# Global attention of a four-layer block: two of every 16 row-maximum units go to ScalarE and GpSimd, and the rows of maxima are carried by DMA

## The diff under test

Of a row's 16 units, the two of key block 0 of heads 0 and 1 are no longer reduced by VectorE. They are computed as a pair into the score banks pS, in turn with the score pairs. ScalarE copies the pair into SBUF (`copy_pair`), GpSimd folds it from 2 x 512 to 2 x 128 columns by subtracting, clamping and adding (`fold`), and VectorE takes the maximum of what is left with one reduction for each row. There is one buffer for the copied pair. The other 14 units of a row are placed 5, 3, 3 and 3 to a key tile, 56 + 20 units ahead of the scores, and the pair of a row is placed in the key tile with five units, six rows ahead of the scores. The maxima of a row are no longer turned by TensorE and copied by ScalarE: VectorE transposes blocks of 32 x 32 (`turn`), and the SyncE queue carries them to DRAM and from there into the query stack. The loads of the later groups' stacks are cut into four pieces between these transfers.

The core of the diff:

```diff
+    NROW = STEPS * NQT
+    PER_ROW = HPG * NKB - 2
+    FOLDED = 128
     K = len(PAIRS) * HD0 + NPART
+    ORDER = ("S00 S01 M1 S10 S11 M0 V0 M0 E1 M1 E0 V1 M1",
+             "S00 M0 S01 M1 S10 S11 V0 M1 V1",
+             "S00 S01 M0 M1 S10 S11 V0 M0 V1",
+             "S00 S01 M0 M1 S10 S11 V0 M0 V1")
...
+        pair_out, excess = k.sb("pair", [P, 2, 512]), k.sb("excess", [P, 2, 256])
+        pair_max = k.sb("pair_max", [P, 2, 2, FOLDED])
+        mpart = k.sb("mpart", [P, NQT, 32], BF16)
+        mT = k.sb("mT", [P, NQT, 32], BF16)
...
-        units = [(n, qt, 2 * jj + r, kb) for n in range(STEPS) for qt in range(NQT) for jj in range(HPG // 2)
-                 for kb in range(NKB) for r in (1, 0)]
-        LAST_OF_QT = (HPG - 2, NKB - 1)
-        LEAD, OUT_KT, ROW_LAG = 12, 1, 2
-        PER_HALF = 2
...
+        LEAD, PAIR_LEAD, PAIR_AT, TURN_LAG, OUT_KT = 20, 6, 4, 4, 1
+        order = [o.split() for o in ORDER]
+        halves = [int(tok[1]) for o in order for tok in o if tok[0] == "M"]
+        assert len(halves) == PER_ROW and halves.count(0) == PER_ROW // 2
+        def of_row(s):
+            left = {r: [(2 * jj + r, kb) for jj in range(HPG // 2) for kb in range(NKB) if (jj, kb) != (0, 0)]
+                    for r in range(2)}
+            return [(s,) + left[halves[(i - LEAD) % PER_ROW]].pop(0) for i in range(PER_ROW)]
+        units = [u for s in range(NROW) for u in of_row(s)]
+        ordinal = {u: i for i, u in enumerate(units)}
+        program = []
+        done = 0
+        def put_unit():
+            nonlocal done
+            if done < len(units):
+                program.append(("unit",) + units[done])
+                done += 1
+        def put_pair(s):
+            if s < NROW:
+                program.append(("pair", s))
+        put_pair(0)
+        while done < NQT * PER_ROW + LEAD:
+            if done % PER_ROW == PAIR_AT and done // PER_ROW + 1 < PAIR_LEAD:
+                put_pair(done // PER_ROW + 1)
+            put_unit()
         for n in range(STEPS):
             for kt in range(KT):
-                for use in rows_due.pop((n, kt), []):
-                    put(opening.setdefault((n, kt), []), use)
-                for hp in range(2):
-                    slot = beside.setdefault((n, kt, hp), [])
-                    for u in units[done:done + PER_HALF]:
-                        put(slot, ("unit",) + u)
-                        if u[2:] == LAST_OF_QT:
-                            rows_due.setdefault((n, kt + ROW_LAG), []).append(("row", u[0], u[1]))
-                    done += PER_HALF
+                for tok in order[kt % 4]:
+                    if tok[0] == "S":
+                        program.append(("score", n, kt, int(tok[1]), int(tok[2])))
+                    elif tok[0] == "V" and (n or kt):
+                        program.append(("times_v",) + ((n, kt - 1) if kt else (n - 1, KT - 1)) + (int(tok[1]),))
+                    elif tok == "E1":
+                        put_pair(n * NQT + kt // 4 + PAIR_LEAD)
+                    elif tok[0] == "M":
+                        put_unit()
                 if kt == OUT_KT and n:
-                    put(closing.setdefault((n, kt), []), ("output", n - 1))
-        last = []
-        put(last, ("output", STEPS - 1))
-        assert done >= len(units) and not rows_due
+                    program.append(("output", n - 1))
+        program += [("times_v", STEPS - 1, KT - 1, hp) for hp in range(2)] + [("output", STEPS - 1)]
+        assert done == len(units)
...
+        pairs = [use for use in program if use[0] == "pair" or (use[0] == "score" and use[4] == 1)]
+        place = {("exp",) + use[1:4] if use[0] == "score" else use: i for i, use in enumerate(pairs)}
...
+            def rows(s):
+                n, qt = divmod(s, NQT)
+                sp.wait_ge(turned, s + 1)
+                sp.dma_start(scratch["rows"][s], mT[:, qt, :]).then_inc(m_out, 16)
+                sp.wait_ge(m_out, 16 * (s + 1))
+                parts = scratch["rows"][s].rearrange("(g c) q -> c g q", g=4)
+                q0 = n % NQ * QC + qt * P
+                for r in range(2):
+                    for jj in range(HPG // 2):
+                        c = (2 * jj + r) * NPART
+                        sp.dma_start(qst[max_rows(r), n // NQ % 2, jj, q0:q0 + P].rearrange("c (g q) -> c g q", g=4),
+                                     parts[c:c + NPART]).then_inc(m_row[s % (2 * NQT)], 16)
...
+            def fold(s):
+                pool.wait_ge(pair_done, place["pair", s] + 1)
+                for half, to in ((256, pair_out[:, :, 0:256]), (FOLDED, pair_max[:, s % 2, :, :])):
+                    one, other, over = pair_out[:, :, 0:half], pair_out[:, :, half:2 * half], excess[:, :, 0:half]
+                    nc.gpsimd.tensor_tensor(out=over, in0=other, in1=one, op=ALU.subtract)
+                    pool.drain()
+                    nc.gpsimd.tensor_scalar(over, over, 3e38, 0.0, ALU.min, ALU.max)
+                    pool.drain()
+                    last = nc.gpsimd.tensor_tensor(out=to, in0=one, in1=over, op=ALU.add)
+                    if half > FOLDED:
+                        pool.drain()
+                last.then_inc(folded, 1)
+            nc.gpsimd.memset(mpart[:, :, :], 0.0)
+            pool.drain()
             take(0)
             take(1)
-            for n in range(STEPS):
+            fold(0)
+            for s in range(NROW):
+                split(s)
+                if s + 1 < NROW:
+                    fold(s + 1)
...
+            def pair_free(i):
+                pe.wait_ge(pair_done, max(i - 1, 0))
+            def max_pair(use):
+                i = place[use]
+                pair_free(i)
+                for j in (1, 0):
+                    last = product(pS[:, 2 * (i % 2) + j, :], use[1], j, 0)
+                last.then_inc(pair_ps, 1)
...
+                i = place["exp", n, kt, hp]
+                if (kt, hp, r) == (0, 0, 0):
+                    for qt in range(NQT):
+                        pe.wait_ge(m_row[n % 2 * NQT + qt], 16 * HPG * (n // 2 + 1))
+                if r == 0:
+                    pair_free(i)
+                rows = stack(r)
+                last = nc.tensor.matmul(pS[:, 2 * (i % 2) + r, :], kst[rows, par, hp, kt * P:(kt + 1) * P],
+                                        qst[rows, par, hp, q0:q0 + QC], start=True, stop=True)
+                if r == 1:
+                    last.then_inc(pair_ps, 1)
...
-                pe.wait_ge(e_sb, (n * KT + kt) * 2 + (hp + 1))
+                pe.wait_ge(pair_done, place["exp", n, kt, hp] + 1)
...
+            def copy_pair(i, s):
+                act.wait_ge(pair_ps, i + 1)
+                act.wait_ge(folded, s)
+                nc.scalar.copy(pair_out[:, :, :], pS[:, pair_banks(i), :]).then_inc(pair_done, 1)
+            def exps(i, n, kt, hp):
+                act.wait_ge(pair_ps, i + 1)
+                act.wait_ge(pv_done, max(n * KT + (kt - 1), 0))
+                nc.scalar.activation(pe_[:, kt % 2, 2 * hp:2 * hp + 2, :], pS[:, pair_banks(i), :],
+                                     ACT.Exp, scale=float(HD0) ** -0.5).then_inc(pair_done, 1)
...
+                i = ordinal[s, j, kb]
+                dve.wait_ge(max_ps, i + 1)
                 nc.vector.tensor_reduce(mxb[:, qt, j, kb:kb + 1], bank(use), AX.X, ALU.max).then_inc(max_sb, 1)
-                if (j, kb) == LAST_OF_QT:
+                if i % PER_ROW == PER_ROW - 1:
                     dve.drain()
-                    dve.wait_ge(m_split, max(n * NQT + qt + 1 - NQT, 0))
+                    dve.wait_ge(folded, s + 1)
+                    nc.vector.tensor_reduce(mxb[:, qt, 0:2, 0], pair_max[:, s % 2, :, :], AX.X, ALU.max)
+                    dve.drain()
+                    dve.wait_ge(m_split, max(s + 1 - NQT, 0))
                     nc.vector.tensor_reduce(mx[:, qt, :], mxb[:, qt, :, :], AX.X, ALU.max).then_inc(max_done, 1)
+                if i % PER_ROW == TURN_LAG - 1 and s:
+                    turn(s - 1)
+            def turn(s):
+                dve.wait_ge(m_split, s + 1)
+                dve.wait_ge(m_out, 16 * max(s + 1 - NQT, 0))
+                nc.vector.transpose(mT[:, s % NQT, :], mpart[:, s % NQT, :]).then_inc(turned, 1)
```

More of the change, by code:

```diff
@@ L746, in _ @@
                 load(c)
-            others = [(const["identb"][:, :], const["identb_d"])] + moves["others"]
+            others = moves["others"]
             for to, src in others:
@@ L786, in full_attention_pass @@
     STEPS = NGRP * NQ
-    NU = HPG * NQT * NKB
+    NROW = STEPS * NQT
+    PER_ROW = HPG * NKB - 2
+    FOLDED = 128
     K = len(PAIRS) * HD0 + NPART
+    ORDER = ("S00 S01 M1 S10 S11 M0 V0 M0 E1 M1 E0 V1 M1",
[3 rows of a table added]
     with ExitStack() as ctx:
@@ L791, in full_attention_pass @@
         pe_ = k.sb("pexp", [P, 2, HPG, QC])
+        pair_out, excess = k.sb("pair", [P, 2, 512]), k.sb("excess", [P, 2, 256])
+        pair_max = k.sb("pair_max", [P, 2, 2, FOLDED])
```

(174 more changed lines are left out.)

## The computation

```python
def _L0_attn_ref(x, w_qkv, w_proj, b_proj):      # x: (2, 2048, 128), normalised
    qkv = jnp.einsum('bnc,cd->bnd', x, w_qkv)
    qkv = qkv.reshape(b, n, 3, 16, 8).transpose(2, 0, 3, 1, 4)
    q, k, v = (qkv[0], qkv[1], qkv[2])
    attn = jnp.einsum('bhnd,bhmd->bhnm', q * 8 ** -0.5, k)
    attn = jax.nn.softmax(attn, axis=-1)
    out = jnp.einsum('bhnm,bhmd->bhnd', attn, v)
    out = out.transpose(0, 2, 1, 3).reshape(b, n, c)
    return jnp.einsum('bnc,cd->bnd', out, w_proj) + b_proj
...
x = x + _L0_attn_ref(_layernorm(x, axis=-1), ...)
x = x + _L0_ffn_ref(...)
x = x + _L1_attn_ref(...)
x = x + _L1_ffn_ref(...)
```

## The kernel as it stood

| what | value |
|---|---|
| profiled execution, and span of its slowest core | 2037.26 us, 2035.5 us |
| VectorE maximum of a unit (128 x 512), 1024 of them | 633.8 us busy, mean 682 ns, idle 22.7 us |
| ScalarE exponential of a pair (128 x 1024), 512 of them | 495.4 us busy, mean 1021 ns, idle 84.2 us |
| TensorE units; scores; probabilities times V | 350.2; 287.2; 274.2 us busy |
| ScalarE copy of a turned row of maxima (3 x 256), 128 of them | 46.6 us busy, mean 364 ns |
| VectorE last maximum of a row (128 x 16 to 4), 64 of them | 10.9 us busy, mean 170 ns |
| TensorE clock granted from 130 to 760 us | 1.00 |

### Profiler output for the unedited kernel

How to read it: one execution, slowest core, us unless ns; L and a number is a source line. 1 busy time by engine, 2 the same in 40 slices (tenths; PEclk the granted TensorE clock), 3 DMA queues, 4 the chain that set the end, 5 groups by cost and what they waited for, 6 DMA issues and landing times. The chain is left out here.

```text
span 2035.5 us, 48491 instructions; the slowest of 8 cores (1996.0 to 2035.5 us)
## 1 busy us (share of the span) xinstructions
PE 1719.8 (84%) x19037; PEld 987.3 (49%) x19037; DVE 1553.6 (76%) x2795; ACT 1382.2 (68%) x2162; POOL 557.7 (27%) x938
## 2 busy tenths in 40 slices
PE   4799999999999995344899767974899999999996
PEld 2122222222222223233788655763477777777775
DVE  6799999999999966985344453543889888888893
ACT  2168888888888894322555535772589898888996
POOL 3000000001000000100000040002877766777671
PEclk9589999999999997666888898996999999999998
DMA  3100000000000001002100112000110101010000
GB/s 102 63 1 1 1 26 8 1 5 29 1 1 1 1 1 43 0 0 65 31 2 2 23 44 49 2 2 21 53 36 13 46 14 45 13 46 23 3 2 8
DMA packets 58586, 42.27 MB, mean 21 GB/s; under 512 B 26652, under 2 KB 53728, under 8 KB 57592
## 3 DMA queue, kind: packets, MB, share of 16 engines
q1 hardware_dynamic: 57784, 38.38, 7.1%
q10 hardware_dynamic: 576, 0.79, 0.1%
HBM read 34.01 MB, written 5.05 MB: 19 GB/s over the span
## 5 line engine op out<-in xcount | busy, mean ns | idle before, releaser
L1066 DVE TENSOR_REDUCE fa_mxb<-fa_pM 128x1 f32<-128x512 f32 x1024 | 633.8, 682 | 22.7 <-PE fa_pM L957 15.4
L1055 ACT ACTIVATE fa_pexp<-fa_pS 128x1024 f32<-128x1024 f32 x512 | 495.4, 1021 | 84.2 <-PE fa_pS L990 82.8
L957 PE MATMUL fa_pM<-A_kst,A_qst 51*128 51x512 bf16 x1024 | 350.2, 403 | 50.1 <-PEq L104 19.8
L990 PE MATMUL fa_pS<-A_qst,A_kst 51*128 51x512 bf16 x1024 | 287.2, 382 | 3.7 <-ACT fa_pexp L1055 2.8
L1003 PE MATMUL fa_pO<-fa_pexp,A_vst 128*32 128x512 f32 x2048 | 274.2, 607 | 0.1
L2381 POOL TENSOR_TENSOR D_qc<-D_qc,D_qs 128x256 f32<-128x256 f32 x256 | 209.7, 845 | 58.7 <-DVE D_qs L2266 53.7
L957 PEld LDWEIGHTS fa_pM<-A_kst,A_qst 51*128 51x128 bf16 x1024 | 81.4, 94 | 243.8 <-DVE fa_mxb L1066 192.4
L990 PEld LDWEIGHTS fa_pS<-A_qst,A_kst 51*128 51x128 bf16 x1024 | 75.7, 94 | 206.5 <-ACT fa_pexp L1055 172.0
L914 POOL CAST fa_mpart<-fa_mx 128x4 bf16<-128x4 f32 x64 | 12.4, 194 | 568.3 <-DVE fa_mx L1070 568.3
L1967 PE MATMUL D_pj<-D_wqk,D_xs 128*128 128x512 f32 x256 | 137.4, 622 | 8.0 <-DVE D_xs L2254 6.3
L2433 POOL TENSOR_TENSOR D_qn<-D_qc,D_rc 128x512 f32<-128x512 f32 x128 | 130.6, 1052 | 6.7 <-issue 6.7
(11 more groups left out here) (297 smaller groups left out, 3278.9 us busy)
## 6 DMA issues: line engine op xcount, KB each, us to landing
D_wqk<-L_ffn_Wqkv SPq DMA_DIRECT2D x6, 1024.0 KB, 7.0
D_wv<-L_ffn_Wqkv SPq DMA_DIRECT2D x6, 512.0 KB, 8.3
D_wo<-L_ffn_Wo SPq DMA_DIRECT2D x6, 512.0 KB, 4.2
D_w<-L_ffn_W SPq DMA_DIRECT2D x6, 341.0 KB
q_parts<-sp_parts SPq DMA_DIRECT2D x4, 384.0 KB, 2.8
k_parts<-sp_parts SPq DMA_DIRECT2D x12, 128.0 KB, 2.7
A_qst<-q_parts SPq DMA_DIRECT2D x24, 64.0 KB
A_kst<-k_parts SPq DMA_DIRECT2D x12, 128.0 KB
```

Of the source, the lines that this page charges most:

```text
L957: nc.tensor.matmul(bank(use), qst[rows, gi % 2, j // 2, q0:q0 + P], kst[rows, gi % 2, j // 2, kb * 512:(kb + 1) * 512], start=True, stop=T ...
L990: last = nc.tensor.matmul(pS[:, 2 * hp + r, :], kst[rows, par, hp, kt * P:(kt + 1) * P], qst[rows, par, hp, q0:q0 + QC], start=True, stop= ...
L1055: nc.scalar.activation(pe_[:, kt % 2, 2 * hp:2 * hp + 2, :], pS[:, pair(hp), :], ACT.Exp, scale=float(HD0) ** -0.5).then_inc(e_sb, 1)
L1066: nc.vector.tensor_reduce(mxb[:, qt, j, kb:kb + 1], bank(use), AX.X, ALU.max).then_inc(max_sb, 1)
```

## Timing with the edit

The kernel now needs 7.4% more time.

The changed kernel takes 2170.03 us (median of four runs, 2166.77 to 2180.73), the kernel before 2017.6 us in the same comparison. The ratio is 1.0744, with a 95% interval of 1.0686 to 1.0803: the change is slower by 7.4%, about 152 us. The profiled execution took 2180.73 us, the span of its slowest core 2178.9 us, against 2035.5 us before.

The account below looks back on a forecast made before the run. The prediction took the cycle through the single pair buffer to bound the attention at 11.2 us a row against 10.4; 58 rows times 0.8 us is 46 us, less 3 us, giving 2059 us, range 2020 to 2095.

Parts of the forecast that it names:

- the ring through a single buffer: Attention's steady stretch: split, fold, pair copy, scores, unit and maxima wait on each other in a cycle, 11.2 us a row.
- TensorE loses only the turning of rows: TensorE in the attention: the change only removes its turning of row maxima; no added cost was put.
- half of the product with V (0.53): TensorE's part of the cycle: half the product's matmuls counted at 0.53 us, within 1.2 us with two scores and the unit.
- a lap: One pass through split, fold, pair copy, TensorE's work and VectorE's maxima, put at 11.2 us a row.
- The fold: GpSimd's folding of the copied pair: four tensor operations, two clamps and six gaps, put at 5.8 us.
- VectorE's and ScalarE's part: Their own work for each attention row: VectorE about 9.5 us instead of 10.4, ScalarE near 8.9 us.

## Looking back

### Why the prediction was right on the direction and wrong on the cause

It forecast a slower kernel, 2059 us with a range of 2020 to 2095, and the time was 2170.03. The cost that decided the time is one that it put at nothing. That the direction came out right is in part luck: the cost that it did name, the ring through a single buffer, makes the kernel only 1.0% slower by itself (2040.26 us, within the range, with the halves of a product put back together).

The main cause of the slower kernel is the place of a unit (one matmul of the row maxima) between the two halves of the product with V in each key tile that still has units; in every fourth key tile two units and the pair stand there. The product is eight matmuls, as the profile counts them, into four groups of 32 output rows, two groups to a half. One directly behind the other the halves overlap: eight matmuls took 1.07 us. With a unit between them each half took 1.05 us, and TensorE's time for the whole product rose from 274.2 to 516.9 us over the kernel. Putting the halves back together, with all else of the change kept, brought the kernel from 2170.03 to 2040.26 us; putting a unit between them in the kernel before, with nothing else of the change, brought that from 2019.06 to 2219.58 us. So the cause is shown from both sides.

- The step that failed: "TensorE loses only the turning of rows", and "half of the product with V (0.53)". The prediction halved the measured 1.07 us as if the eight matmuls ran one after another. They ran side by side, so half of them take as long as all of them: 0.99 us from the start of a half to the next instruction, against 1.00 us for the whole. For four key tiles that is about 4 us more on TensorE in each row. The row grew by less, from 10.4 to 13.0 us, because TensorE had time to spare before: VectorE, busy 193.66 of 200 us, set the row, and four scores and four units took TensorE 1.50 us of a key tile (405.25 to 406.75 in its trace), where four scores and three units take 0.96 us in the kernel before with a unit between the halves, in which TensorE is full.
- Of this overlap the Trainium skill's page "TensorEngine Tiling (Array Packing)", under "Tiling Modes", says that different tiles can load weights and multiply in parallel, and that a change of the tiling mode drains TensorE. The trace agrees with the first: eight matmuls in 1.07 us, four in 1.05. For the second it has only the distance of 0.31 us from the start of the unit between the halves to the second half; whether a drain is in it no run here shows.
- The ring through the single pair buffer (split, fold, copy, score, unit, maxima, then the next split) was argued rightly as a mechanism and closely in size: 11.2 us a lap was forecast, 0.53 of it for half a product, and with the halves together, where no product lies in the lap, it took 10.85 us. The fold, forecast at 5.8 us, took 5.77 (410.98 to 416.75 in the changed kernel), in part by luck: its tensor operations on 512 elements took 1.27 us where 1.17 was put, its clamps 0.61 and 0.40 where 0.7 and 0.45 were. But the ring did not set the changed kernel's time: TensorE's own work, 12.58 us in the row looked at, was longer than a lap, which I estimate at 11.8 us there (10.85 and 0.99 for the half product), and a second pair buffer alone left the kernel at 2168.74 us. With the halves together the ring is what is left of the loss, and a second buffer then took 36 us off, to 2004.2 us.
- VectorE's and ScalarE's part was right: the unit's maximum stayed at 684 ns (682 before) beside a busy GpSimd, the folded pair's took 0.42 us, and the pair copy 1.01 us. In the changed kernel itself VectorE fell from 193.66 to 152.77 busy us of 200, since it waited for TensorE. With the halves together and two pair buffers VectorE was busy 9.4 us and ScalarE 8.8 us of a row, where 9.5 and 8.9 were forecast, and the change gains 0.7% (0.5 to 0.9%) against the kernel before. That row still takes 10.1 us, and what holds the rest is not shown.

### What to carry to other kernels

When a group of matmuls is measured as one time, ask whether they run one after another or side by side in the array before dividing it: the busy time, divided by their number, against the mean of one tells (274.2 us for 2048 here, 134 ns each, against a mean of 607). A reordering that slips another matmul between matmuls which overlapped can then be a cost of its own, as the units were here; other instructions in that place were not run. And two faults in one change can hide each other: the second buffer was worth nothing with the halves apart (2168.74 us against 2170.03) and 36 us with them together.

### What the runs showed of the hardware that was not expected

Four 128x32 matmuls in f32 into two of the four groups of 32 output rows took 1.05 us, eight into all four groups 1.07 us, both at the granted clock of 1.00. With a single unit of 512 columns between the halves in 237 key tiles the kernel before took 2219.58 us instead of 2019.06. GpSimd's fold, with six operations on 512 and 256 elements, left VectorE's reductions from PSUM at their length: 684 ns against 682.
